# Softmax attention's prologue in another order: first maxima moved ahead of most transposes and the gates

**Trace summary.** How to read it: one execution, slowest core, us unless ns; L and a number is a source line. 1 busy time by engine, 2 the same in 40 slices (tenths; PEclk the granted TensorE clock), 3 DMA queues, 4 the chain that set the end, 5 groups by cost and what they waited for, 6 DMA issues and landing times. The chain is left out here.

```text
span 1011.9 us, 18407 instructions
## 1 busy us (share of the span) xinstructions
PE 910.0 (90%) x6696; PEld 473.2 (47%) x6696; DVE 704.1 (70%) x1074; ACT 626.1 (62%) x1355; POOL 355.4 (35%) x341
## 2 busy tenths in 40 slices
PE   3869999999999999997999999598779999999996
PEld 2722344434344444446888888232223444444443
DVE  4597889999899899912333348877776777776653
ACT  3226768687878778772333223476467778877874
POOL 2100101022535343001666642254564547554300
PEclk9555889999999999997999999799689999999999
DMA  5413333523223241005777653129996999999700
GB/s 168 153 63 128 123 154 117 179 89 107 89 104 106 91 168 33 9 8 165 222 215 221 195 174 95 42 63 143 150 105 81 117 98 103 104 104 115 85 11 22
DMA packets 80671, 114.31 MB, mean 113 GB/s; under 512 B 12899, under 2 KB 57957, under 8 KB 77893
## 3 DMA queue, kind: packets, MB, share of 16 engines
q1 hardware_dynamic: 74228, 95.27, 47.1%
q0 software_dynamic: 6352, 17.86, 5.2%
HBM read 56.00 MB, written 33.57 MB: 89 GB/s over the span
## 5 line engine op out<-in xcount | busy, mean ns | idle before, releaser
L773 DVE TENSOR_REDUCE a_nmax<-quad 128x2 f32<-128x1024 f32 x256 | 302.6, 1221 | 36.6 <-PE quad L473 34.6
L653 ACT ACTIVATE a_probs<-bank 128x512 f32<-128x512 f32 x340 | 191.2, 597 | 55.4 <-PE bank L490 31.9
L1663 ACT ACTIVATE a_late<-quad 128x256 f32<-128x256 f32 (+3 forms) x512 | 180.4, 461 | 39.3 <-PE quad L1453 38.6
L502 PE MATMUL av<-a_probs,a_va 128*32 128x256 f32 x2048 | 172.2, 410 | 0.9 <-ACT a_probs L653 0.6
L1803 DVE SCALAR_TENSOR_TENSOR a_late<-a_late,const 128x512 f32<-128x512 f32 x128 | 117.5, 926 | 74.0 <-ACT a_late L1663 73.7
L473 PE MATMUL quad<-k_stack,q_stack 24*128 24x512 f32 x512 | 137.7, 537 | 10.4 <-DVE a_nmax L773 7.0
L490 PE MATMUL bank<-q_stack,k_stack 26*128 26x512 f32 x340 | 139.6, 519 | 1.8 <-DMA q_stack<-a_nparts 1.8
L653 ACT ACTIVATE a_probs<-misc 128x512 f32<-128x512 f32 x172 | 102.8, 597 | 48.7 <-PE bank L490 35.7
L1089 POOL DMA_INDIRECT expert_rows<-m_ob,m_xr x78 | 74.7, 957 | 107.1 <-DVE m_ob L1192 78.4
L1453 PE MATMUL quad<-q_stack,k_stack 96*128 96x256 bf16 (+3 forms) x512 | 104.2, 304 | 7.6 <-ACT a_late L1663 3.8
L1464 PE MATMUL av<-a_late,a_va 128*32 128x512 f32 (+3 forms) x1024 | 96.6, 450 | 5.0 <-DVE a_late L1814 4.3
(11 more groups left out here) (255 smaller groups left out, 1380.8 us busy)
## 6 DMA issues: line engine op xcount, KB each, us to landing
m_wu<-packed_weights SPq DMA_DIRECT2D x39, 384.0 KB, 3.5
spread<-a_parts SPq DMA_DIRECT2D x48, 256.0 KB
q_stack<-a_parts SPq DMA_DIRECT2D x96, 128.0 KB, 7.4
k_stack<-a_parts SPq DMA_DIRECT2D x96, 128.0 KB, 7.7
q_stack<-spread SPq DMA_DIRECT2D x8, 1024.0 KB, 5.4
k_stack<-spread SPq DMA_DIRECT2D x8, 1024.0 KB, 7.9
sorted_rows<-in_shape_constants POOLq DMA_DIRECT2D x5, 1040.0 KB, 5.4
m_xr<-sorted_rows SPq DMA_DIRECT2D x39, 130.0 KB, 2.9
```

Of the source, the lines that this page charges most:

```text
L502: last = pe.matmul(av[STRIP * j:STRIP * (j + 1), at], va[b % 2][:, kt, GH * j + c, :], probs[:, (GH * s + j) % 8, at], start=(kt == 0 and ...
L653: act.activation(probs[:, (GH * s + j) % 8, :], col_bank(n)[:, :], ACT.Exp, scale=scale).then_inc(col_free, 1)
L773: dve.tensor_reduce(nmax[quad % 2][:, at:at + 2 * TT:TT], row_slot(n)[:, :, :], AX_X, ALU.max, negate=True)\
L1663: act.activation(probs[:, (64 * b + n) % 12, kt * P:T], quad[:, n % 4, kt * P:T], ACT.Square, bias=1.0, scale=0.25)\
```

**Old kernel.**

| | us |
|---|---|
| median of three runs (1012.36 to 1013.43) | 1012.79 |
| the profiled execution | 1013.7 |
| its span in the trace | 1011.9 |
| PE busy / DVE busy / ACT busy / POOL busy | 910.0 / 704.1 / 626.1 / 355.4 |

**Reference program.**

```python
xn = _layernorm(x)                        # x: 8 x 512 x 128
q, k, v = (split_heads(_binlinear(xn, W, b)) for W, b in ...)   # 16 heads of 8
att = jax.nn.softmax(jnp.einsum('bhtd,bhsd->bhts', q, k) * scale, axis=-1)
s = _binlinear(merge(jnp.einsum('bhts,bhsd->bhtd', att, v)), Wp, bp)
scores = jax.nn.softmax(xn.reshape(-1, 128) @ gate_w, axis=-1)  # 8 experts
...
x = x + s * _silu(moe(xn, scores, ...))
```

**Patch.** Weights of q and k are loaded and binarised first, those of v and the output after them. Chunk 0 and two weights are loaded through ScalarE's queue. All transposes of the prologue go through the rotating banks (`cols`). Projections now lead by three batches, so chunks 0, 1 and 2 are projected in the prologue. Maxima begin right after chunk 2's transposes; the transposes of chunks 3 to 7, the gates, chunk 2's projections, the second layer's weights and the logits stand between them. GpSimd scales chunks 3 to 7, VectorE splits the first k. Gate scores are computed with the experts as output rows (a gate padded to 32 columns, 512 tokens per matmul) and transposed back. The exponentials of the gate move into the loop's step 2.

```diff
-        GATHER_AT, TURN_AT, PROJECT_AT, QK_AT, VALUES_AT, COUNT_AT = (1, 3), 5, 7, (9, 11), 13, 22
+        GATHER_AT, TURN_AT, PROJECT_AT, COUNT_AT, LOGITS_AT = (1, 3), 5, 7, 22, -2
+        LEAD = 3
+        def qk_at(b):
+            return (3, 7) if b == 0 else (9, 11)
+        def values_at(b):
+            return 11 if b == 0 else 13
...
-        cols = [("qk", 0, 0), ("qk", 0, 1), ("v", 0, 0), ("qk", 1, 0), ("qk", 1, 1)]
+        cols = [("w", 0, 0), ("x", 0, 0), ("qk", 0, 0), ("qk", 0, 1), ("x", 1, 0), ("w", 1, 0), ("qk", 1, 0), ("qk", 1, 1), ("v", 0, 0),
+                ("x", 2, 0), ("x", 3, 0), ("x", 4, 0), ("x", 5, 0), ("x", 6, 0), ("x", 7, 0), ("gates", 0, 0), ("gates", 1, 0),
+                ("qk", 2, 0), ("qk", 2, 1), ("w1", 0, 0), ("w1", 1, 0)]
...
 # GpSimd
-            pool.wait_ge(small, 16 * 5)
+            pool.wait_ge(ident_in, 48)
             for op in range(2):
                 pool.tensor_copy(laid[:, op, :]...
+            split_one(0, 0, split_q)
+            scale(3)
             split_one(1, 0, split_q)
             split_one(1, 1, split_k)
+            for c in range(4, B):
+                scale(c)
+            split_one(2, 0, split_q)
+            split_one(2, 1, split_k)
...
 # TensorE
-            def gates(c):
-                pe.wait_ge(ln_stored, c + 1)
-                for t in range(TT * c, TT * (c + 1)):
-                    last = pe.matmul(av[:, EXPERTS * t:EXPERTS * (t + 1)], S["xnT"][:, t * P:(t + 1) * P], S["gate"][:, :],
+            def gates(h):
+                n = col_no["gates", h, 0]
+                wait(pe, small, 48)
+                wait(pe, col_free, max(n - 2, col_no["x", GH * h + GH - 1, 0] + 1))
+                for j in range(GH):
+                    c = GH * h + j
+                    last = pe.matmul(col_bank(n)[STRIP * j:STRIP * (j + 1), :], S["gate"][:, :], S["xnT"][:, T * c:T * (c + 1)],
+                                     start=True, stop=True, skip_group_check=True)
...
             turn_x(0)
-            turn_x(1)
...
             q_k(0, 0)
             q_k(0, 1)
+            turn_x(1)
+            turn_w(1)
+            q_k(1, 0)
+            q_k(1, 1)
             values(0)
             output_bias()
-            for c in range(2, B):
-                turn_x(c)
-                gates(c - 2)
-            gates(B - 2)
-            gates(B - 1)
-            q_k(1, 0)
-            q_k(1, 1)
-            pe.wait_ge(loaded1, 16 * 6)
+            turn_x(2)
...
             for s in range(-AHEAD, 0):
                 maxima(s + AHEAD, 0)
+                if s == -8:
+                    turn_x(3)
+                if s == -7:
+                    turn_x(5)
+                if s == -6:
+                    turn_x(7)
+                if s == -5:
+                    gates(1)
+                if s == -4:
+                    q_k(2, 1)
+                if s == -3:
+                    turn_w1(1)
                 maxima(s + AHEAD, 1)
+                if s == LOGITS_AT:
+                    logits()
                 if s + AHEAD == TT:
                     turn(0)
-            pe.wait_ge(route_step, 1)
+                if s == -8:
+                    turn_x(4)
+                if s == -7:
+                    turn_x(6)
+                if s == -6:
+                    gates(0)
+                if s == -5:
+                    q_k(2, 0)
+                if s == -4:
+                    turn_w1(0)
...
 # VectorE
+            wait(dve, col_free, n + 1)
+            dve.tensor_copy(parts[1][:, 0, :], full[1][:, :]).then_inc(first_high, 1)
+            dve.wait_ge(first_high, 1)
+            dve.tensor_tensor(parts[1][:, 1, :], full[1][:, :], parts[1][:, 0, :], ALU.subtract).then_inc(split_k, 1)
+            invert(2)
+            scale(2)
+            measure(3)
+            measure(4)
+            invert(3)
...
```

More of the change, by code:

```diff
@@ L237, in attention0 @@
                 units.append(("count", 0, 0))
+            if s == LOGITS_AT:
+                units.append(("logits", 0, 0))
             if (s + AHEAD) % TT == 0 and TT <= s + AHEAD <= LAST:
@@ L309, in _, with load_x @@
             xv = io["L0_attn_x"].rearrange("b (t p) c -> b p t c", p=P)
-            for n, name in enumerate(("Wq", "Wk", "Wv", "Wp")):
-                sp.dma_start(w[:, n, :], io["L0_attn_" + name]).then_inc(loaded, 16)
-            sp.dma_start(S["x"][:, 0:TT, :], xv[0]).then_inc(S["x_loaded"][0], 16)
+            def load_x(c):
+                sp.dma_start(S["x"][:, TT * c:TT * (c + 1), :], xv[c]).then_inc(S["x_loaded"][c], 16)
+            sp.dma_start(w[:, 0, :], io["L0_attn_Wq"]).then_inc(loaded, 16)
+            sp.dma_start(w[:, 1, :], io["L0_attn_Wk"]).then_inc(loaded, 16)
             sp.dma_start(S["const"][:, :], io["shape_constants"][:, 0:CONST_COLS]).then_inc(ident_in, 16)
[L314 to L321, removed]
+            sp.dma_start(biases[:, 0, :], io["L0_attn_bq"].rearrange("(o c) -> o c", o=1)).then_inc(ident_in, 16)
+            sp.dma_start(biases[:, 1, :], io["L0_attn_bk"].rearrange("(o c) -> o c", o=1)).then_inc(ident_in, 16)
+            load_x(1)
+            load_x(2)
             wait(sp, ones_set, 1)
+            sp.dma_start(S["gate"][:, 0:EXPERTS], io["L0_ffn_gate_w"]).then_inc(small, 16)
+            sp.dma_start(S["bv"][:, :], io["L0_attn_bv"].rearrange("(c o) -> c o", o=1)).then_inc(small, 16)
+            sp.dma_start(S["bp"][:, :], io["L0_attn_bp"].rearrange("(o c) -> o c", o=1).broadcast_to([P, C])).then_inc(small, 16)
+            wait(sp, ones_set, 2)
             for spread_ in S["spread"]:
@@ L326, in _ @@
                       .then_inc(ones_in, 16)
+            for c in range(3, B):
+                load_x(c)
             spread(0, 0)
@@ L329, in _ @@
             stack(0)
+            spread(1, 0)
+            spread(1, 1)
+            stack(1)
             for n, name in enumerate(("Wq", "Wk")):
@@ L341, in _ @@
                         max_rows(NG * b + 2 + c)
[L342 to L346, removed]
+                    if c == 2 and b + LEAD < B:
+                        spread(b + LEAD, 0)
+                        spread(b + LEAD, 1)
+                    if c == 3 and b + LEAD < B:
+                        stack(b + LEAD)
             for name, source, times in (("w1", "cn_w1", 1), ("w2", "cn_w2", 1), ("w3", "cn_w3", 2), ("w4", "cn_w4", 4),
@@ L365, in split_one, with scale @@
                 pool.tensor_copy(pt[:, 0, :], f[:, :]).then_inc(high, 1)
-                wait(pool, high, 2 * b + op + 1)
+                wait(pool, high, 2 * b + op if b else 1)
                 pool.tensor_tensor(pt[:, 1, :], f[:, :], pt[:, 0, :], ALU.subtract).then_inc(done, 1)
+            def scale(c):
+                wait(pool, inverted, c + 1)
+                for t in range(TT * c, TT * (c + 1)):
+                    last = pool.tensor_scalar(x[:, t, :], x[:, t, :], mean_var[:, t, 0:1], rstd[:, t:t + 1], ALU.subtract, ALU.mult)
+                last.then_inc(scaled, 1)
+            pool.memset(S["gate"][:, :], 0.0).then_inc(ones_set, 1)
             pool.memset(yn[:, :, :], 1.0).then_inc(ones_set, 1)
-            pool.wait_ge(small, 16 * 5)
-            for op in range(2):
-                pool.tensor_copy(laid[:, op, :].rearrange("o (d c r) -> o r c d", d=DH, c=NG),
-                                 biases[:, op, :].rearrange("o (r c d) -> o r c d", r=GH, c=NG)).then_inc(laid_out, 1)
             for i in range(2):
@@ L450, in values, with logits @@
                 last.then_inc(col_mm, 1)
-            def gates(c):
-                pe.wait_ge(ln_stored, c + 1)
-                for t in range(TT * c, TT * (c + 1)):
-                    last = pe.matmul(av[:, EXPERTS * t:EXPERTS * (t + 1)], S["xnT"][:, t * P:(t + 1) * P], S["gate"][:, :],
-                                     start=True, stop=True)
-                last.then_inc(gate_mm, 1)
+            def gates(h):
[6 more added lines that the diff above has]
+                                     start=True, stop=True, skip_group_check=True)
+                last.then_inc(col_mm, 1)
+            def logits():
+                n = row_no["logits", 0, 0]
+                wait(pe, row_free, n - 1)
+                wait(pe, col_free, col_no["gates", 1, 0] + 1)
+                for h in range(2):
+                    for m in range(TT):
+                        last = pe.transpose(row_slot(n)[:, h, m * P:(m + 1) * P], by_expert[:, h, m * P:(m + 1) * P], S["ident"])
+                last.then_inc(row_mm, 1)
             def output_bias():
+                wait(pe, small, 48)
+                wait(pe, col_free, col_no["w", 1, 0] + 1)
                 pe.matmul(S["quad"][:, 2, 0:C], S["bv"][:, 0:1].broadcast_to([C, P]), wT[:, 3 * C:4 * C],
@@ L544, in count, with turn_w, turn_w1 @@
                 pe.matmul(row_slot(n)[:, 1, 0:NT * E], S["ones"], chosen, start=True, stop=True).then_inc(row_mm, 1)
+            def turn_w(k):
+                n = col_no["w", k, 0]
+                pe.wait_ge(multiplied, k + 1)
```

(107 more changed lines are left out.)

151 lines of the change are left out of this document (63 added, 88 removed).

**Forecast.** The prediction took the kernel, where the change acts, as bound by a chain, not an engine. First score 11 us earlier and loop some 2 us shorter left 999.8 from 1012.8; it predicted 999.5 us, range 991 to 1005.

**After the run.** Run time went down by 1.3%.

The time went from 1012.58 to 999.85 us (medians of four runs each); the ratio is 0.9874, with a 95% interval of 0.9849 to 0.9898. The profiled execution after took 1002.02 us, the slowest of its four (996.45 to 1002.02); its span is 1000.2 us.

A forecast was written before the change was run, and what follows sets the result against it.

The forecast's parts named there:

- The first maximum, forecast at 28.5 us: Prologue: maxima begin near 28.5 us instead of 50.84, 22 us earlier.
- The wait of about 14 us: Prologue: 14.3 us pass with the first stacks landed before the first maxima start; the change removes this.
- The stack was put 8 us earlier: Prologue: q and k weights prepared alone, biases not waiting, VectorE splitting k bring the stack forward by an estimated 8 us.
- a stretch of 30 us: From first maximum to first score: added TensorE work makes it grow from 18.7 to about 30 us.
- Five transposes: Between the maxima on TensorE: five chunk transposes at 1.09 us, 5.5 us together.
- gates, logits and weights: Between the maxima on TensorE: gates, logits and second-layer weights, by estimate 7 us.
- the two projections: Between the maxima on TensorE: two projections, 3.6 us.
- the rival that the prediction priced at the whole gain: Between the maxima: a chunk GpSimd scales late holds them; costing all 13 us gives about 1014 us; slower, chance 0.03.
- 5 us of TensorE's idle time: Between first maximum and first score: TensorE's idle 5 us absorb a third of the 16 us of added work.
- one pair of projections less: Attention loop: it holds one q and k pair less, some 2 us.
- one chance in three to an earlier rise: Score loop: denser stretch ahead lifts the clock sooner, some ten steps faster, a further 4 to 8 us; one in three.

The follow-up runs named there:

- another kernel with the same prologue: The kernel after with batch 0's projections in the loop at steps 9 and 11, values at 13: 1006.12 us, 0.9913 of before.
- before, projections early: The kernel before with batch 0's loop projections (of chunk 2) at steps 3 and 7 instead of 9 and 11: 1010.61 us, 0.9975 of before.
- after, lead of two: The kernel after with projections two batches ahead again, chunk 2's back in the loop at steps 9 and 11: 1007.85 us, 0.9955 of before.
- after, VectorE scales: The kernel after with chunks 3 to 5 scaled on VectorE instead of GpSimd: 997.01 us, 0.9869 of before.
- that, projections at steps 0 and 2: The kernel after with chunks 3 to 5 scaled on VectorE and batch 0's projections at steps 0 and 2: 999.06 us, 0.9847 of before.
- that, halves too: The kernel after with VectorE scaling chunks 3 to 5, projections at steps 0 and 2, first q and k stacks in two halves: 997.03 us, 0.9821 of before.
- VectorE scales, halves, steps 3 and 7: The kernel after with VectorE scaling chunks 3 to 5, first stacks in two halves, projections kept at steps 3 and 7: 993.85 us, 0.9802 of before.

**Why the prediction was right.**

The measured 999.85 us lies 0.35 us from the forecast 999.5. The main cause is that the first maxima no longer wait behind TensorE's prologue with their data already landed: the first maximum starts at 30.4 instead of 50.8 us, and the first score at 59.3 instead of 69.6 us. With the maxima alone put back to the end of the prologue the first score fell back to 68.0 us and the kernel took 1006.19 us (0.9937 of before, against 0.9874): half of the gain. Most of the rest of the gain has a cause that the prediction held possible, for another reason than the true one.

**The first maximum, forecast at 28.5 us, came at 30.4.** The wait of about 14 us went as said. The stack was put 8 us earlier by estimate; its issue moved by 6.4 us (29.37 to 22.97), and these missing 1.6 us are most of the 1.9 us by which the first maximum came later than forecast. The earlier stack is not hidden slack: with nothing but the biases' wait shortened in the kernel before, the first maximum came 2.7 us earlier and the time fell by 0.25%.

**What comes back between the maxima, forecast as a stretch of 30 us, was 28.9.** The sum was right, its parts less so, and luck was in it. Five transposes took 5.6 us and gates, logits and weights 1.94 + 1.64 + 1.97 + 1.04 = 6.6 us (forecast 7), but the two projections took 2.25 us, not 3.6, since the clock was high for some us there. In return TensorE stood idle some 3 us for chunks that GpSimd scaled at 0.78 us a tile. That is the rival that the prediction priced at the whole gain (13 us, which by its own sum gives 1012.8 us, not the 1014 it names): real, but small, because only three transposes waited, for 0.43, 1.28 and 1.27 us. The forecast set 5 us of TensorE's idle time against this work; the trace before has 6.9 us in that stretch (busy 11.80 of 18.71 us), and 4.8 us were left idle after. In the one trace of another kernel with the same prologue the clock was low there: the projections took 4.2 us, the stretch 32.2 us, and the first score came at 62.8 us. So the 10.2 us by which the first score came earlier are one execution's figure, and 6.7 us another's. The gates by expert rows were needed: in the old form they took 14.0 us in place of 5.5, the first score came at 71.5 us and the kernel took 1007.53 us.

**The loop, forecast 2 us shorter for one pair of projections less, was 6.1 us shorter.** This term was too small, and the clock is why. The prediction gave one chance in three to an earlier rise, by a denser stretch ahead of the loop. The rise did come, at about 77.6 instead of 107 us, but not from the density ahead. With the kernel after unchanged but for the projections of its first batch in the loop, q and k at steps 9 and 11 instead of 3 and 7 and the values at 13 instead of 11, the loop lost its whole gain (380.5 us from first to last score, as before, against 374.6), the clock rose at 103 us and the kernel took 1006.12 us (0.9913 of before). And the kernel before with a single unused projection added at step 3 rose at about 85 us and was faster, at 1010.16 us (0.9966). At the low clock a half step of the loop takes 1.74 us, at the high one 1.23 us, as the timeline of the kernel before shows, by the starts of two neighbouring groups at either clock:

```profile
98.72 1.08 PE L502 MATMUL av<-a_probs,a_va 128*32 128x256 f32 x8
...
100.46 1.08 PE L502 MATMUL av<-a_probs,a_va 128*32 128x256 f32 x8
...
104.38 2.08 PE L441 MATMUL bank<-xnT,wT 128*128 128x512 f32 x2
...
107.66 0.64 PE L502 MATMUL av<-a_probs,a_va 128*32 128x256 f32 x8
...
108.89 0.64 PE L502 MATMUL av<-a_probs,a_va 128*32 128x256 f32 x8
```

The projection at 104.38 us is the first in that loop. A mean clock of 0.94 over 384 us is about 46 us at the low level, one of 0.96 over 378 us about 30 us. The 16 us between them, at 0.51 us in 1.74 saved, are 4.7 us, and two projections less at 1.13 us are 2.3 us; their 7.0 us cover the 6.1 us.

**Why the total still met the forecast.** In the profiled execution what follows the loop took 4.6 us more (558.2 to 562.8), most of it in the second layer, at a mean clock of 0.96 instead of 0.99. No code there was changed. Fourteen kernels with the same code there were traced, one execution each, and from the loop's last group of weighted sums to the end they took 555.2 to 564.9 us: 559.4 before and 564.0 after, but 558.1 and 561.9 in the two kernels that differ from the kernel after only in the loop's first projections or in the place of the maxima. So the loss lies within what executions differ by, and nothing shows that it belongs to the change. The close agreement is partly luck: the loop's extra 4 us and this loss nearly cancel in the one execution that was traced, and that execution, at 1002.02 us, was the slowest of four, while the forecast met their median.

**What to carry to other kernels.**

In a prologue that fills each engine's queue in program order, look for data that has landed while its first user still stands behind work that nobody needs yet; here 14 us of such waiting went, and with the maxima alone put back the kernel took 6.3 us longer. What is then put between the critical steps must come from an engine that keeps up: tiles from a slower engine hold a fixed order, and an engine that waits anyway can make them (with VectorE's scaling and a first stack in two halves the kernel reached 993.85 us). After such a move read the granted clock of the next stage: a loop that looks fully busy can run at the low clock for tens of us, as here from 70 to 107 us, and one projection of 128 rows by 512 columns at the loop's step 3 ended that here at 84.8 us, though one at step 0 did not.

**What the runs showed of the hardware.**

A fully busy TensorE stayed at the low clock. In the kernel before it was busy 10.00 of 10 us from 80 to 90 and from 90 to 100 us, at 0.50 (1.2 GHz), with matmuls of 24 or 26 rows and of 32 columns:

```profile
80.00:90.00 10.00, 10.00 (x69) 3.02 (x65) 7.41 (x9) 5.71 (x11) 0.74 (x1) 0.50 0.83 311
...
100.00:110.00 10.00, 10.00 (x71) 3.07 (x75) 7.11 (x10) 6.57 (x12) 2.38 (x3) 0.65 0.01 2
```

The Trainium skill ("TensorE: Matmul & The Clock Gate", section "What's actually happening") says that activity releases the throttle; by that rule the loop should have risen soon after it filled, and these rows disagree as far as busy time is the measure. In thirteen of fourteen kernels the rise came 1.6 to 4.7 us after the start of the loop's first projection of 128 rows by 512 columns, wherever that stood (rises read from the share of a 10 us window at 1.00):

| kernel | first projection in the loop, us | clock rises, us |
|---|---|---|
| before | 104.4 | 107.0 |
| before, early biases | 102.0 | 106.0 |
| before, projections early | 83.1 | 87.8 |
| before, unused one at step 3 | 83.2 | 84.8 |
| after | 73.1 | 77.6 |
| after, maxima at the end | 81.8 | 86.0 |
| after, old gates | 84.7 | 87.4 |
| after, lead of two | 95.3 | 98.8 |
| after, projections late | 98.4 | 103.0 |
| after, VectorE scales | 71.5 | 76.2 |
| that, projections at steps 0 and 2 | 61.6 | 65.0 |
| that, halves too | 57.0 | 60.4 |
| VectorE scales, halves, steps 3 and 7 | 67.8 | 70.8 |

The exception is the unused projection at step 0 of the kernel before, begun at 72.4 us: the clock did not rise until 108.4 us, 2.5 us after the next projection began. In the kernels with VectorE's scaling a projection at step 0 was followed by a rise within 4 us. What makes that difference stays open.
